# Eight experts in a computed order, each on its own tokens, and a GpSimd subtraction in four pieces

**Profiler page.** How to read it: one execution, slowest core, us unless ns; L and a number is a source line. 1 busy time by engine, 2 the same in 40 slices (tenths; PEclk the granted TensorE clock), 3 DMA queues, 4 the chain that set the end, 5 groups by cost and what they waited for, 6 DMA issues and landing times. The chain is left out here.

```text
span 335.2 us, 6305 instructions; the slowest of 8 cores (327.5 to 335.2 us)
## 1 busy us (share of the span) xinstructions
PE 277.5 (83%) x2660; PEld 231.9 (69%) x2660; DVE 214.1 (64%) x360; ACT 117.0 (35%) x241; POOL 158.0 (47%) x115
## 2 busy tenths in 40 slices
PE   1347869969899993999999899888983958999994
PEld 0224646369799992999999797677751745788883
DVE  2409775498376679577765967888587485554442
ACT  1500006224233321333342333429212355654551
POOL 7004530099958795299999965423496000000000
PEclk9975859999999996999999999999996965999998
DMA  4899630046856364064558293940030000000000
GB/s 89 299 306 318 195 83 0 2 130 247 301 203 250 127 224 154 11 242 153 224 202 297 50 313 69 320 134 4 2 125 1 2 2 2 0 2 1 2 2 31
DMA packets 16404, 42.91 MB, mean 128 GB/s; under 512 B 2868, under 2 KB 10216, under 8 KB 12792
## 3 DMA queue, kind: packets, MB, share of 16 engines
q0 software_dynamic: 3456, 25.17, 21.1%
q1 hardware_dynamic: 11912, 16.94, 16.9%
q10 hardware_dynamic: 1008, 0.40, 0.4%
HBM read 42.24 MB, written 0.26 MB: 127 GB/s over the span
## 5 line engine op out<-in xcount | busy, mean ns | idle before, releaser
L212 POOL TENSOR_TENSOR g_ws_lows<-g_ws_raw 128x2048 bf16<-128x2048 f32 x26 | 95.2, 3668 | 35.8 <-DMA g_ws_raw<-in_L_xattn_Wkv 25.4
L803 PE MATMUL banks<-g_sh_zt,g_ws_raw 128*128 128x256 bf16 x640 | 97.2, 275 | 11.1 <-DVE g_e_hg L861 6.9
L803 PEld LDWEIGHTS banks<-g_sh_zt,g_ws_raw 128*128 128x128 bf16 x640 | 72.7, 135 | 15.2 <-DVE g_e_hg L861 7.9
L820 PE MATMUL banks<-g_ws_raw,g_e_hg 128*128 128x256 bf16 x384 | 67.3, 276 | 0.7 <-DVE g_e_hg L861 0.6
L803 PE MATMUL banks<-g_sh_zt,g_ws_lows 128*128 128x256 bf16 x320 | 61.6, 274 | 0.0
L861 DVE TENSOR_TENSOR g_e_hg<-banks,g_e_hg 128x512 bf16<-128x512 f32 x48 | 33.0, 688 | 32.3 <-ACT g_e_hg L845 32.1
L193 POOL DMA_INDIRECT g_ws_raw<-in_L_ffn_W,g_ws_idx x24 | 32.2, 1343 | 42.9 <-PE banks L727 22.3
L845 ACT ACTIVATE g_e_hg<-banks 128x512 bf16<-128x512 f32 x48 | 28.7, 597 | 67.8 <-DVE banks L855 67.3
L820 PE MATMUL banks<-g_ws_lows,g_e_hg 128*128 128x256 bf16 x192 | 52.0, 271 | 0.0
L855 DVE SCALAR_TENSOR_TENSOR banks<-banks,g_eb_col,g_e_acted 128x256 f32<-128x256 f32 x64 | 28.1, 485 | 25.3 <-PE banks L803 25.2
L212 DVE TENSOR_TENSOR g_ws_lows<-g_ws_raw 128x2048 bf16<-128x2048 f32 x12 | 41.6, 3464 | 3.0 <-DMA g_ws_raw<-in_L_ffn_W,g_ws_idx 2.4
(11 more groups left out here) (256 smaller groups left out, 353.8 us busy)
## 6 DMA issues: line engine op xcount, KB each, us to landing
g_ws_raw<-in_L_ffn_w SPq DMA_DIRECT2D x16, 512.0 KB, 6.1
g_ws_raw<-in_L_xattn_Wkv SPq DMA_DIRECT2D x4, 1024.0 KB, 27.9
g_ws_raw<-in_L_xattn_Wq SPq DMA_DIRECT2D x1, 1024.0 KB, 6.1
g_ws_raw<-in_L_xattn_Wout SPq DMA_DIRECT2D x1, 1024.0 KB, 5.6
dp_ctx<-in_ctx SPq DMA_DIRECT2D x1, 512.0 KB, 9.9
g_ws_raw<-in_L_ffn_W,g_ws_idx POOLq DMA_INDIRECT x24, 7.0
g_sh_x<-in_x SPq DMA_DIRECT2D x1, 256.0 KB, 7.4
dp_win<-in_L_xattn_W_in SPq DMA_DIRECT2D x1, 256.0 KB, 16.1
```

What stands on the lines that cost most here:

```text
L212: eng.tensor_tensor(self.lows[:, i % self.SLOTS, :], self.raw[:, i % self.SLOTS, :], self.tops(i), ALU.subtract).then_inc(self.s_lowv if s ...
L803: mm = pe.matmul(self.S.ps[:, bank, i * T:(i + 1) * T], self.in_weights(which, wp)[:, k, cols], self.S.zt[:, ap, k, :], start=(j == 0), st ...
L820: mm = pe.matmul(self.S.ps[:, self.YB[e % 2], b * D:(b + 1) * D], self.hg[:, n % self.SLOTS, ap, i * T + b * P:i * T + (b + 1) * P], self. ...
```

**Starting point.**

| | before |
|---|---|
| time, median of 3 runs | 351.59 us (339.59 to 353.94) |
| the profiled execution: time, span | 336.89 us, 335.2 us |
| spans of the 8 cores | 327.5 to 335.2 us |
| TensorE busy (instructions) | 277.5 us, 83% (2660) |
| VectorE busy | 214.1 us, 64% (360) |
| ScalarE busy | 117.0 us, 35% (241) |
| GpSimd busy | 158.0 us, 47% (115) |
| DMA | 42.91 MB, mean 128 GB/s |

**Reference program.**

```python
def _L0_ffn_ref(x, Wg, bg, W0, b0, W1, b1, W2, b2):
    gate_logits = x @ Wg + bg
    top_vals, top_idx = jax.lax.top_k(gate_logits, 2)
    w = jax.nn.softmax(top_vals, axis=-1)
    combine = jnp.sum(jax.nn.one_hot(top_idx, 8) * w[..., None], axis=-2)
    h = jnp.einsum('td,edh->eth', xf, W0) + b0[:, None, :]          # d = 256, h = 1024
    g = jax.nn.silu(jnp.einsum('td,edh->eth', xf, W1) + b1[:, None, :])
    y = jnp.einsum('eth,ehd->etd', h * g, W2) + b2[:, None, :]
    out = jnp.einsum('te,etd->td', combine.reshape(n * s, 8), y)
```

**Change tried.** The router (top two by logits) is now computed first, and TensorE counts each expert's tokens and each token's place among them. VectorE ranks the experts by their count; the ranks are the order in which experts are used, so the indirect DMAs take their row indices from that result. The expert of rank r has a fixed room of at most 2T/r tokens: 256, 256, 170, 128, 102, 86, 74 and 64, 1136 in all. A one-hot matrix on TensorE brings the chosen tokens into these columns (dispatch), gate and up matmuls run on them, the rows of the down product are scaled by the token's weight and split into two bfloat16 parts, and the turned one-hot matrix adds them back to their places in one PSUM bank (combine). Hidden tiles go in groups of two for the three first ranks and of four for the others, 22 groups where there were 32. GpSimd's subtraction of a chunk is issued as four instructions of 512 columns; VectorE's stays whole. Of the 24 expert chunks VectorE now has 12 (8 before), of the last chunks (Wq, Wout, the second experts) none (2 before). Memory of the scratch buffers is placed otherwise, and the biases' columns are ordered by the ranks.

```diff
+RANK_CAPS = [min(T, (2 * T // r + 1) // 2 * 2) for r in range(1, E + 1)]
+RANK_AT = list(itertools.accumulate(RANK_CAPS, initial=0))
+FAR = float(T)
...
     def on_vector(self, i):
         if i < self.FFN0:
-            return i in (1, 3)
+            return i in (2, 3)
         if i < self.Q:
-            return (i - self.FFN0) % 3 == 2
-        return i in (self.OUT, self.FFN1 + 1)
+            return i - self.FFN0 == 1 or (i - self.FFN0) % 2 == 0 and i - self.FFN0 != 2
+        return False
...
     def low(self, eng, i):
         self.landed(eng, i)
-        eng.tensor_tensor(self.lows[:, i % self.SLOTS, :], self.raw[:, i % self.SLOTS, :], self.tops(i), ALU.subtract
-                          ).then_inc(self.s_lowv if self.on_vector(i) else self.s_lowp, 1)
+        pieces = 1 if self.on_vector(i) else self.PIECES
+        for n in range(pieces):
+            cols = slice(n * self.WIDTH // pieces, (n + 1) * self.WIDTH // pieces)
+            eng.tensor_tensor(self.lows[:, i % self.SLOTS, cols], self.raw[:, i % self.SLOTS, cols], self.tops(i)[:, cols], ALU.subtract
+                              ).then_inc(self.s_lowv if self.on_vector(i) else self.s_lowp, 1)
     def ready(self, eng, i):
         mine = self.on_vector(i)
-        eng.wait_ge(self.s_lowv if mine else self.s_lowp, sum(self.on_vector(j) == mine for j in range(i + 1)))
+        eng.wait_ge(self.s_lowv if mine else self.s_lowp, (1 if mine else self.PIECES) * sum(self.on_vector(j) == mine for j in range(i + 1)))
...
+    def count(self, pe):
+        bank, ones = self.S.ps[:, self.LOGITB, :], self.S.ones[:, 0:P]
+        pe.wait_ge(self.s_mask, 1)
+        for b in range(NT):
+            pe.matmul(bank[:, self.COUNTS:self.COUNTS + E], ones, self.mask[:, b, :], start=(b == 0), stop=(b == NT - 1))
+        for b in range(NT):
+            at = self.PLACES + b * E
+            mm = pe.matmul(bank[:, at:at + E], self.strict[:, :], self.mask[:, b, :], start=True, stop=(b == 0))
+            for before in range(b):
+                mm = pe.matmul(bank[:, at:at + E], ones, self.mask[:, before, :], start=False, stop=(before == b - 1))
+        mm.then_inc(self.s_counts, 1)
...
+    def order(self, dve):
+        link, bank, square = self.S.link, self.S.ps[:, self.LOGITB, :], [P, E, E]
+        tmp = self.tmp[:, 0, :, :]
+        dve.wait_ge(self.s_counts, 1)
+        link(dve.scalar_tensor_tensor(out=self.key[:, :], in0=bank[:, self.COUNTS:self.COUNTS + E], scalar=float(E), in1=self.desc[:, :],
+                                      op0=ALU.mult, op1=ALU.add))
+        link(dve.tensor_tensor(tmp, self.key[:, :].unsqueeze(1).broadcast_to(square), self.key[:, :].unsqueeze(2).broadcast_to(square),
+                               ALU.is_gt))
+        link(dve.tensor_reduce(self.rank[:, :], tmp, AX.X, ALU.add))
+        link(dve.tensor_tensor(self.R[:, :, :], self.ranks[:, :].unsqueeze(2).broadcast_to(square),
+                               self.rank[:, :].unsqueeze(1).broadcast_to(square), ALU.is_equal))
+        link(dve.tensor_tensor(tmp, self.R[:, :, :], self.rows_of[:, :].unsqueeze(1).broadcast_to(square), ALU.mult))
+        link(dve.tensor_reduce(self.key[:, :], tmp, AX.X, ALU.add))
+        dve.tensor_copy(self.stream.idx[:, :], self.key[:, :]).then_inc(self.s_idx, 1)
+    def by_rank(self, dve, out, values):
...
+    def together(self, r):
+        return 2 if RANK_CAPS[r] > P else 4
...
+    def mark(self, dve, r):
+        shape = [P, NT, RANK_CAPS[r]]
+        dve.wait_ge(self.router.s_qr, 1)
+        dve.tensor_tensor(self.place[:, :, self.slots(r)], self.router.slots[:, 0:RANK_CAPS[r]].unsqueeze(1).broadcast_to(shape),
+                          self.router.qr[:, :, r].unsqueeze(2).broadcast_to(shape), ALU.is_equal).then_inc(self.s_marked, 1)
...
+    def dispatch(self, pe, r):
+        pe.wait_ge(self.s_marked, r + 1)
+        if r == 0:
+            pe.wait_ge(self.s_zlo, 1)
+        if r == 1:
+            pe.wait_ge(self.s_wslot, 1)
+        if r >= 2:
+            pe.wait_ge(self.s_pt, r - 1)
+        if r == 2:
+            pe.wait_ge(self.router.s_cwTs, 1)
+        for a in range(2):
+            for k in range(KD):
+                for b in range(NT):
+                    mm = pe.matmul(self.part_of_dispatch(r, a, k), self.zs[:, b, a, k:D:KD], self.place[:, b, self.slots(r)],
+                                   start=(b == 0), stop=(b == NT - 1))
+        mm.then_inc(self.s_disp, 1)
...
+    def up(self, pe, n):
+        r, ms = self.groups[n]
+        cap = RANK_CAPS[r]
+        if n == self.first[r]:
+            pe.wait_ge(self.s_za, r + 1)
+            if r < 3:
+                pe.wait_ge(self.s_zv, r + 1)
+        for which, bank, done in (0, self.GB[n % 2], self.s_gate), (1, self.UB[n % 2], self.s_up):
+            chunk = self.chunks(r)[which]
+            if n >= 2:
+                if which == 0:
+                    pe.wait_ge(self.s_act, self.tiles_before[n - 1])
+                else:
+                    pe.wait_ge(self.s_lo, n - 1)
+            for j, (wp, ap) in enumerate(PASSES):
+                if n == self.first[r]:
+                    if j == 0:
+                        self.stream.landed(pe, chunk)
+                    if wp == 1:
+                        self.stream.ready(pe, chunk)
+                for i, m in enumerate(ms):
+                    for k in range(KD):
+                        at = (2 * ap + k) * cap
+                        mm = pe.matmul(self.S.ps[:, bank, i * cap:(i + 1) * cap], self.stream.part(chunk, wp, KD)[:, k, m:HID0:self.TILES],
+                                       self.ztr[:, r % 2, at:at + cap], start=(i == 0 and j == 0 and k == 0),
+                                       stop=(j == 2 and k == KD - 1), skip_group_check=True)
+            mm.then_inc(done, 1)
+    def down(self, pe, n):
+        r, ms = self.groups[n]
+        cap, chunk = RANK_CAPS[r], self.chunks(r)[2]
+        if n == self.first[r] and r >= 2:
+            pe.wait_ge(self.s_ylo, self.tile_at[r - 1])
+        pe.wait_ge(self.s_lo, n + 1)
+        for j, (wp, ap) in enumerate(PASSES):
+            if n == self.first[r]:
+                if j == 0:
+                    self.stream.landed(pe, chunk)
+                if wp == 1:
+                    self.stream.ready(pe, chunk)
+            for i, m in enumerate(ms):
+                for st, rows in self.token_tiles[r]:
+                    at = i * cap + st * P
+                    mm = pe.matmul(self.S.ps[0:rows, self.YB[r % 2], st * D:(st + 1) * D], self.hg[:, n % self.SLOTS, ap, at:at + rows],
+                                   self.stream.part(chunk, wp, self.TILES)[:, m, :],
+                                   start=(m == 0 and st == 0 and j == 0), stop=(m == self.TILES - 1 and j == 2), skip_group_check=True)
+        used = (n == self.last[r]) + 2 * (n + self.LAG in self.last)
+        if used:
+            mm.then_inc(self.stream.s_used, used)
+    def combine(self, pe, r):
+        pe.wait_ge(self.s_pt, r + 1)
+        pe.wait_ge(self.s_ylo, self.tile_at[r + 1])
+        if r == 0:
+            pe.wait_ge(self.s_zv, 3)
+            pe.wait_ge(self.router.s_b2, 32)
+            pe.wait_ge(self.router.s_cwTs, 1)
+            for b in range(NT):
+                pe.matmul(self.S.ps[:, self.XB, b * D:(b + 1) * D], self.router.cwT[:, b, :], self.router.b2row[:, :],
+                          start=(b == 0), stop=False, skip_group_check=True)
+        for st, rows in self.token_tiles[r]:
+            for b in range(NT):
+                for a in range(2):
+                    mm = pe.matmul(self.S.ps[:, self.XB, b * D:(b + 1) * D], self.pt[0:rows, r % 2, st, b * P:(b + 1) * P],
+                                   self.y[0:rows, r % 2, st, a, :], start=False, stop=(r == E - 1 and a == 1), skip_group_check=True)
+        mm.then_inc(self.s_comb, 1)
...
+    def weighted_high(self, act, r):
+        act.wait_ge(self.stream.s_used, self.chunks(r)[2] + 1)
+        act.wait_ge(self.s_wslot, 1)
+        if r >= 2:
+            act.wait_ge(self.s_comb, r - 1)
+        for st, rows in self.token_tiles[r]:
+            t = self.tile_at[r] + st
+            act.activation(self.y[0:rows, r % 2, st, 0, :], self.S.ps[0:rows, self.YB[r % 2], st * D:(st + 1) * D], ACT.Copy,
+                           scale=self.wslot[0:rows, t:t + 1]).then_inc(self.s_yhi, 1)
...
+    def multiply(self, dve, n):
+        r, ms = self.groups[n]
+        cap, bank = RANK_CAPS[r], self.S.ps[:, self.UB[n % 2], :]
+        dve.wait_ge(self.s_up, n + 1)
+        for i, m in enumerate(ms):
+            cols, bias = slice(i * cap, (i + 1) * cap), self.bcol[:, 1, m * E + r:m * E + r + 1]
+            dve.wait_ge(self.s_act, self.tiles_before[n] + i + 1)
+            dve.scalar_tensor_tensor(out=bank[:, cols], in0=bank[:, cols], scalar=bias, in1=self.acted[:, n % 2, cols],
+                                     op0=ALU.add, op1=ALU.mult).then_inc(self.s_prod, 1)
+    def low(self, dve, n):
```

(200 more changed lines are left out.)

376 lines of the change are left out of this document (270 added, 106 removed).

**Forecast.** TensorE, at about 96 us and closely followed by transfers, GpSimd and VectorE, plus 12 us of waits, makes the expert block 108 us instead of 141. 33 us less gives 304 or 318 us; the middle is 311, range 294 to 328.

**Effect.** Faster: a run takes 3.4% less time than it did.

The changed kernel takes 328.44 us, median of 4 runs (326.28 to 331.95), against 345.59 us for the kernel before, median of 4 (338.66 to 353.94). The ratio is 0.966 with a 95% interval of 0.957 to 0.976: 3.4% faster. The kernel before is spread widely because some of its executions are disturbed; the ratio leaves those out, so the gain it shows is smaller than the two medians suggest.

The account below looks back on a forecast made before the run.

Parts of the forecast that it names:

- the forecast gain of 33 us: Whole kernel: 33 us less, giving 304 us from the profiled 336.9 and 318 from the median of 351.6.
- the forecast 108: First expert block: about 108 us instead of 141, with hand-over waits of 12 us included.
- hand-over waits of 12 us: First expert block: waits between four resources of nearly equal load, 12 us, giving a block of about 108 us.
- The four sums: First expert block: TensorE about 96 us, expert weight transfers 86, GpSimd about 91, VectorE about 90.
- GpSimd's sum: First expert block: 12 chunks of 3.66 us and 24 requests of 1.33 us, 76 us; with side jobs about 91.
- TensorE's own time: First expert block: gate and up 84 to 47 us, down 42 to 29; TensorE needs about 96 us, 31 less.
- The term for narrow matmuls: First expert block: 10 us allowed because matmuls of 64 to 102 columns run no faster than their weights load.
- The router's longer chain takes that back: Ahead of the block: the router's longer chain cancels the norm's gain from 5.98 to 2 us.
- The transfers: First expert block: 25.17 MB of expert weights take 86 us at 292 GB/s, starting after the router at about 50 us.
- The rival told in the forecast: First expert block: each expert waits 18 us for weights and hand-overs; block 144 us, kernel about 355; slower 0.03.
- the norm's two operations: Norm before the first experts: 5.98 us behind GpSimd's long instruction, shortening to 2 us.

**Why the prediction was wrong.**

The forecast was 311 us (294 to 328), by a block (the first experts, from the first gate matmul to the last matmul) of 108 us instead of 141. The measured 328.4 us lies just outside, and the ratio of 0.966 is about a third of the gain. The direction was right, the size was not. The number came closer than the mechanism: 311 is the middle between 304 us, counted from 336.9, and 318 us, counted from a median of 351.6, and the kernel before took 336.8 and 338.1 us as medians of 7 and 13 later runs. From there the forecast gain of 33 us leads to 304 us, 24 below the measured time.

**The main cause.** The expert block fell by 8.8 us (142.9 to 134.1, median of the cores), not by 33. TensorE's work, which the change cuts, no longer sets its length alone: two programs run in a fixed order and wait for each other. One is GpSimd's, with the requests for weights, the rests and side jobs (constants and conversions for later stages) in one line, 112.6 us busy in the block as against 114.0 before. The other is TensorE's, which waits for those rests and gives back the slots for which the requests wait. The numbers that show it, each against the changed kernel's 134.1 us: with about 20 us of GpSimd's side jobs moved ahead of the block, where it idles anyway, and nothing else changed, 126.1 us; with its subtraction whole, 6.4 us less GpSimd work, 127.7 us; with three quarters of most of its subtractions left out, 35 us less GpSimd work, 121.8 us. Taking 31 us of matmuls from TensorE gave only 9.4 us, and its waits for GpSimd doubled, from 11.8 to 24.3 us. What is shown is that the two lines are coupled, so that a microsecond taken from either gives back only a part: work off GpSimd's line shortens the block with TensorE's matmuls untouched, and large cuts of TensorE's work mostly become waits. No single run brought the block to the forecast 108, so the whole gap of 26 us isn't accounted for by one of them.

**"With four resources so near each other I expect hand-over waits of 12 us": this is the step that failed.** The four sums (TensorE 96, transfers 86, GpSimd 91, VectorE 90 us) were treated as work that runs side by side, with a fixed 12 us on top of the longest. GpSimd's is one in-order line of unlike jobs, and at 102.9 us it began the subtraction that TensorE wanted only after two requests and two side jobs; TensorE stood still for 5.3 us. TensorE's waits came to 17.7 us in all, and stayed at 14.4 us with the side jobs moved. With most of GpSimd's rests left out they stayed at 11.0 us, though TensorE hardly waited for GpSimd then: VectorE's line has the same fault, and waited 5.7 us for a chunk of the fifth expert with the second expert's result behind it. In the forecast's own terms the missing 26 us are 6 of waits (17.7 against 12) and 20 of TensorE's time (116.4 against 96), and most of the 20 follows from the waits, by a lower clock, as told below.

**GpSimd's sum was too small, about 91 us against 112.6.** It priced a chunk at the whole instruction's 3.66 us, though the diff cuts it in four: four pieces took 4.04 us undisturbed and 4.6 on average from 90 to 205 us. And it left out chunks for later stages that are subtracted before the block ends. Over the block there were 57 pieces and 63.5 us where the forecast had 44, beside 28.7 us of requests and 20 us of side jobs, where it had 32 and 15:

```profile
L220 POOL TENSOR_TENSOR g_ws_lows<-g_ws_raw 128x512 bf16<-128x512 f32 x57 | 63.5, 1147 | 4.4 <-DMA g_ws_raw<-in_L_ffn_W,g_ws_idx 4.3
L198 POOL DMA_INDIRECT g_ws_raw<-in_L_ffn_W,g_ws_idx x20 | 28.7, 1433 | 33.3 <-PE banks L997 17.3 <-PE banks L1075 13.3 <-issue 2.6
```

(Groups of the kernel after, GpSimd, 68 to 202 us: busy us, mean ns of one, idle time before and what ended it. L220 are the subtractions, L198 the requests, L1075 TensorE's down matmuls.)

**TensorE's own time, forecast 96 us, was 116.4.** The term for narrow matmuls was about right: those of 128 to 64 columns all take 0.06 us from start to start, so the four experts with room for fewer than 128 tokens gain nothing over 128. The kernel after, first 128 columns (15 in 0.94 us), then 64 columns (16 in 0.96 us):

```profile
141.81 1.10 PE L1055 MATMUL banks<-e_ztr,g_ws_raw 128*128 128x128 bf16 x15
142.75 0.65 PE L1055 MATMUL banks<-e_ztr,g_ws_lows 128*128 128x128 bf16 x8
...
191.18 1.12 PE L1055 MATMUL banks<-e_ztr,g_ws_raw 128*128 128x64 bf16 x16
192.14 0.65 PE L1055 MATMUL banks<-e_ztr,g_ws_lows 128*128 128x64 bf16 x8
```

Two terms were missing. The third expert's 48 down matmuls alternate between token tiles of 128 and 42 rows and take 0.22 us each instead of 0.11, some 5 us. And the granted clock in the block fell from 0.98 to 0.89, since TensorE stands idle more: after 3.1 us of waiting it ran at half clock, eight combine matmuls in 1.66 us where eight took 0.89 at full clock (95.88 to 96.77 us). By an estimate from the paces at full clock (gate and up 57 us, down 34, all else 12) TensorE's work is 103 us, which leaves 13 for the clock. With dummy matmuls in the four longest waits the clock was 0.96 and TensorE's own matmuls took about 109 us. But this gave the kernel next to nothing, 2.2 us of block: it is a consequence of the waits, not the cause of the length. The row after the 3.1 us wait (L1097 is a combine matmul):

```profile
122.44 1.87 PE L1097 MATMUL banks<-e_y,e_pt 128*128 128x256 bf16 x8 [3.12 <-DVE e_y L1146]
124.10 2.73 PE L1075 MATMUL banks<-g_ws_raw,g_e_hg 128*128 128x256 bf16 x8
```

**"The router's longer chain takes that back" was too kind.** The forecast let the router's chain cost what the norm gains, about 4 us. The block starts 5.5 us later (60.1 to 65.6), with the norm 5.2 us shorter in the slowest core. TensorE waits 2.0 us for the router's choice and 4.2 us for the matrix that orders the biases, which VectorE computes behind a chunk's subtraction of 2.28 us; turning the biases then takes 3.95 us, where the kernel before took about 1.1.

**The transfers were rightly no bound of their own.** The order of the experts is known at 44.0 us and the first four chunks are requested by 50.5; TensorE never waited for weights in the block, and the longest such wait was 4.1 us on GpSimd and 3.9 us on VectorE. The rival told in the forecast, that late requests and eight orders of reading keep the block at 144 us, did not come: the DMA queues moved 196 GB/s in the block against 188.

**The norm got shorter for another reason than the four pieces.** The forecast had the norm's two operations ahead of the first experts fall from 5.98 to 2 us. They fell to 0.74, since GpSimd subtracts nothing at that time: it ended its last chunk of Wkv at 31.5 us and then waited for the experts' order. With GpSimd's subtraction put back whole they took 0.74 us too. GpSimd in the kernel before, beside the norm at 38.76 us, then in the kernel after, around the norm at 34.98 us:

```profile
37.38 7.21 POOL L212 TENSOR_TENSOR g_ws_lows<-g_ws_raw 128x2048 bf16<-128x2048 f32 x2 [7.32 <-DMA g_ws_raw<-in_L_xattn_Wkv]
```

```profile
25.38 6.07 POOL L220 TENSOR_TENSOR g_ws_lows<-g_ws_raw 128x512 bf16<-128x512 f32 x5
44.27 1.20 POOL L198 DMA_INDIRECT g_ws_raw<-in_L_ffn_W,g_ws_idx  x1 [12.82 <-DVE g_ws_idx L841]
```

**What the four pieces do give is after the block, which the forecast left out.** With whole subtractions TensorE waited 6.0 and 2.9 us for the norm ahead of the latent attention, and the part behind the block was 130.8 us long instead of 123.7. Within the block the pieces cost 6.4 us. On the kernel before, the pieces alone gave a ratio of 0.992 (0.986 to 0.998), with the rest 5.6 us shorter and the block 3.7 us longer; everything else of the change, with whole subtractions, gave 0.987 (0.978 to 0.996). The Trainium skill, in "SBUF — State Buffer", under "Who interferes with whom", says that VectorE and GpSimd share a pair of ports, which a tensor_scalar on VectorE can need too, and that the one that comes first holds it for its whole instruction while the other blocks. The trace agrees: two operations that take 0.74 us beside an idle GpSimd took 5.98 us beside whole subtractions of 3.6 us, and 1.46 us beside pieces of 1.04.

**What to carry to other kernels.**

When a change cuts the work of the engine that sets the pace, write out the other engines' programs in order, with the jobs for later stages in their places: an in-order queue delivers the thing that is waited for only after all that stands before it, so its length is a bound that the sum of four overlapping resources does not show. Put side jobs where that engine idles; here 20 us of them cost 8 us inside the block and nothing ahead of it, where GpSimd waits for the experts' order and for free slots. Here, cutting an expert's tokens below 128 columns bought nothing on TensorE (0.06 us a matmul from 128 down to 64), and a leftover tile can cost more than it saves: the third expert's 170 columns save 96 x (0.11 - 0.075) = 3 us of gate and up matmuls, and its alternating tiles cost 5 us.

**What the runs showed of the hardware that was not expected.**

Matmuls of 128, 102, 86, 74 and 64 columns with a new weight block each all ran at 0.060 to 0.065 us from start to start at the full granted clock; 170 columns took 0.075 us, 256 columns 0.11 us. The Trainium skill, in "TensorE: Matmul & The Clock Gate", under "Back-to-back issue gap", gives about 81 ns for a sustained stream of weight loads and matmuls of 128 columns; this case measures 61 to 63 ns, and the measurement decides.

Down matmuls whose weight blocks alternate between 128 and 42 columns took 0.22 us each, and 0.165 us when they changed at every second one, at a granted clock of 1.00; neighbours of equal width took 0.11 us. Each change of width thus costs about 0.11 us, by this estimate from the three paces. "TensorEngine Tiling (Array Packing)" of the Trainium skill, under "Key Properties", says that changing the tiling mode drains TensorE. A cost at each change would fit that, but no run here shows that a change of mode is what happens.

A higher clock can be worth nothing: raised from 0.89 to 0.96 by dummy matmuls in the block, it shortened the block by 2.2 us of 134.1.
